# Attention units of a graph and attention kernel, with scores, row maximum and exponential one slot further ahead

### What does this kernel compute?

```python
# layer 0: MLP, dense graph attention, MLP, masked graph attention
out = relu(x @ mlp1_w + mlp1_b);   r = out
out = elu(gat(relu(out), None, W_fc, a_fc)) + r          # gat ends in an elu of its own
out = relu(out @ mlp2_w + mlp2_b); r = out
out = relu(elu(gat(relu(out), adj, W_hand, a_hand)) + r)
x = layernorm(x + out)
# layer 1: attention with 4 heads of 32, masked by adj
q, k, v = (x @ w.T + b for each)                          # heads of 32
scores = q @ k.T / sqrt(32);  scores = where(adj == 0, -inf, scores)
out = softmax(scores) @ v @ wo.T + bo
x = layernorm(x + out)
```

### What does the change do?

`SHIFT` and `AHEAD` grow by one, the exponential goes by `AHEAD`, and V moves one slot. The sum u - SHIFT + AHEAD stays the same, so scores, row maximum and exponential of a unit keep their slot number, and its transpose, the copy of it, the products and everything placed by `late` come one slot later. On VectorE the copy of V moves ahead of `residual0`, since both are now in slot 27.

```diff
-    SHIFT = 25
-    AHEAD = 2
+    SHIFT = 26
+    AHEAD = 3
...
-    X1T_AT, Q_AT, K_AT, V_AT = 18, 19, 20, 26
+    X1T_AT, Q_AT, K_AT, V_AT = 18, 19, 20, 27
...
@@ ScalarE, slot
-                b, n = unit(m + 1)
+                b, n = unit(m + AHEAD - 1)
                 if b is not None:
                     exponentials(b, n)
...
@@ VectorE, slot
+                if there(t) and u == V_AT:
+                    values(t)
+                if there(h):
                     for c in range(NC):
                         if u == Z_AT[c]:
                             residual0(h, c)
...
-                    if u == V_AT:
-                        values(t)
```

### Where does the old version spend its time?

How to read it: one execution, slowest core, us unless ns; L and a number is a source line. 1 busy time by engine, 2 the same in 40 slices (tenths; PEclk the granted TensorE clock), 3 DMA queues, 4 the chain that set the end, 5 groups by cost and what they waited for, 6 DMA issues and landing times.

```text
span 1341.6 us, 21859 instructions
## 1 busy us (share of the span) xinstructions
PE 1149.5 (86%) x8330; PEld 895.3 (67%) x8330; DVE 865.0 (64%) x2168; ACT 842.1 (63%) x1297; POOL 49.1 (4%) x40
## 2 busy tenths in 40 slices
PE   7888988899888998899887988889988898878784
PEld 5767667776677766767676766767667676745452
DVE  4766566766857568665767668575676656675552
ACT  1452585477835786457854778357863588666863
POOL 0001000010000000010000100001000100010000
PEclk9999999899999999999998999999999998987998
DMA  5000200010000210002000110002100020002000
GB/s 183 7 26 1 79 1 1 1 46 27 24 1 1 56 40 1 1 1 72 24 1 1 44 28 25 1 1 56 40 1 1 1 56 25 1 1 56 9 1 16
DMA packets 37542, 32.14 MB, mean 24 GB/s; under 512 B 3648, under 2 KB 30272, under 8 KB 37440
## 3 DMA queue, kind: packets, MB, share of 16 engines
q1 hardware_dynamic: 37440, 30.75, 8.2%
HBM read 13.96 MB, written 4.19 MB: 14 GB/s over the span
## 4 chain that ended last, share of the span: by engine, by line
PE 64%; DVE 18%; ACT 9%; issue 9%; DMA 0%; POOL 0%; DVEq 0%; SPq 0%; ACTq 0%; POOLq 0%
PE px L348 14%; PE pturn L450 13%; PE po L464 8%; PE px L396 7%; PE pscore L441 5%; DVE sm L1041 5%; ACT pt L771 3%; DVE pw L909 3%; PE px L323 2%; DVE pw L936 2%; PE px L366 2%; PE px L316 2%; PE px L337 2%; PE px L422 2%; ACT pw L721 1%
## 5 line engine op out<-in xcount | busy, mean ns | idle before, releaser
L1041 DVE CUSTOM_DVE_ANT_0 sm<-pscore,mask 128x1024 f32<-128x1024 f32 x256 | 312.8, 1222 | 325.5 <-PE pscore L441 213.9
L771 ACT ACTIVATE pt<-pturn 128x1024 f32<-128x1024 f32 x256 | 261.4, 1021 | 290.3 <-PE pturn L450 289.9
L450 PE MATMUL pturn<-ident,sm 128*128 128x128 f32 x2048 | 277.2, 280 | 57.2 <-ACT pt L771 56.7
L450 PEld LDWEIGHTS pturn<-ident,sm 128*128 128x128 f32 x2048 | 239.7, 144 | 101.6 <-issue 90.3
L763 ACT ACTIVATE sm<-sm,nb 128x1024 f32<-128x1024 f32 x256 | 292.6, 1143 | 1.5 <-DVE nb L1045 1.5
L348 PE MATMUL px<-hx,pw 128*128 128x257 f32 x1024 | 253.3, 396 | 20.1 <-DVE att L971 12.2
L348 PEld LDWEIGHTS px<-hx,pw 128*128 128x128 f32 x1024 | 197.3, 198 | 68.0 <-DVE att L971 15.3
L441 PE MATMUL pscore<-kst,qst 96*128 96x512 f16 x512 | 157.1, 388 | 9.5 <-DVE mx L1041 9.0
L396 PEld LDWEIGHTS px<-h2x,pw 128*128 128x128 f32 x1024 | 131.2, 201 | 14.2 <-DVE pw L936 8.9
L396 PE MATMUL px<-h2x,pw 128*128 128x129 f32 x1024 | 135.2, 285 | 6.1 <-DVE pw L936 5.5
L464 PE MATMUL po<-pt,vs 128*32 128x256 f32 x2048 | 120.8, 389 | 1.2 <-ACT pt L771 1.2
(11 more groups left out here) (129 smaller groups left out, 1143.6 us busy)
## 6 DMA issues: line engine op xcount, KB each, us to landing
el<-in_x SPq DMA_DIRECT2D x8, 512.0 KB, 4.1
pt<-in_adj SPq DMA_DIRECT2D x1, 4096.0 KB, 14.9
xin<-in_x SPq DMA_DIRECT2D x8, 512.0 KB, 4.1
qst<-xin SPq DMA_DIRECT2D x32, 128.0 KB, 2.7
kst<-rrep SPq DMA_DIRECT2D x32, 128.0 KB, 2.6
out_y<-on SPq DMA_DIRECT2D x16, 256.0 KB, 2.2
qst<-xin SPq DMA_DIRECT2D x32, 64.0 KB, 2.2
kst<-rrep SPq DMA_DIRECT2D x32, 64.0 KB, 2.0
```

The costliest lines, as they stand in the source:

```text
L450: last = nc.tensor.transpose(pturn[:, jt * P:(jt + 1) * P], sm[:, n % NS, jt * P:(jt + 1) * P], ident[:, :])
L771: nc.scalar.activation(pt[:, buffer, tile_of_pair, :], pturn[:, :], ACT.Copy).then_inc(s_kept.sem, 1)
L1041: nc.vector.tensor_tensor_reduce(out=sm[:, n % NS, :], in0=pscore[:, :], in1=mask[:, n // H, :], scale=1.0, scalar=-3.0e38, op0=ALU.add, o ...
```

### What were the times without the change?

| | |
|---|---|
| median of 3 runs | 1347.96 us (1342.93 to 1348.02) |
| profiled execution, its time | 1343.36 us |
| its span | 1341.6 us |
| TensorE busy | 1149.5 us, 86% |
| TensorE weight loads | 895.3 us, 67% |
| VectorE busy | 865.0 us, 64% |
| ScalarE busy | 842.1 us, 63% |
| mean granted TensorE clock | 0.962 |
| chain that ended last | TensorE 64%, VectorE 18%, ScalarE 9%, issue 9% |

### Did it help?

The kernel now needs 4.2% more time.

The changed kernel takes 1402.11 us (median of 4 runs, 1398.22 to 1406.51) against 1345.46 us before: ratio 1.0422, 95% interval 1.0381 to 1.0463. It is slower, as forecast, but by 57 us where 6 to 9 were forecast, outside the range of 1338 to 1370 us.

What follows compares the result with a forecast made beforehand. TensorE, busy 86% of the span, was taken to set the pace, with its idle waits able to move the time. 1348 - 28 + 39 = 1359 us, given as 1354, range 1338 to 1370; slower by over 0.5% had chance 0.48.

Steps and rivals of the forecast that it cites:

- the losing side of the sum: Slot 26 idle 25 us, `oT` copy on ScalarE 5, slot 18 wait 7, tail 2: together plus 39 us.
- That the lead buys nothing: Transposes also wait for the previous unit's `pturn` copy behind an earlier exponential, so an exponential one slot older removes nothing.
- The 20 us gained at the head output transposes: Their 3.5 us wait for the `oT` copy behind eight weight operations goes: about 6 cycles times 3.4 us, minus 20.
- The 8 us gained by products in slot 2 instead of 1: Moving the 3.66 us products lets VectorE start its masking earlier, perhaps minus 8 us.
- The wait in slot 26 behind the ELU exponentials: With products and V gone, TensorE idles about 3.6 us in each of 7 cycles until ScalarE copies `pturn`: plus 25 us.
- The wait in slot 18 for the normalised rows: Their transposes, no longer behind products, wait for the 2.14 us normalisation: plus 7 us.
- The 5 us for ScalarE's `oT` copy: The copy lands where ScalarE sets the pace: plus 5 us.
- The end: The tail gets one slot more: plus 2 us.
- The discount: Slack behind some losses takes them up, so the likeliest time is 1354 us, not the summed 1359.

### Why was the prediction right in direction and wrong in size?

**The main cause.** The kernel works through the graphs in cycles of 32 slots. With SHIFT up by one, the transposes, the products with V, V itself and the output stages stand one slot later against the graph layers, and in four places of each cycle (slots 14, 18, 22 to 23 and 26) TensorE then waits where that work used to cover another engine, or where an output stage meets a slow slot of ScalarE. A full cycle went from 157.2 to 164.1 us (mean of cycles 3 to 7). When the shift alone was kept and the extra lead of scores, row maximum and exponential taken back, the kernel took 1394.65 us, with 1402.11 for the whole change and 1344.47 before. With lead and shift both kept, three of the four places were mended by four edits (the second ELU one slot later, V's products one slot earlier again, the first half's layer norm ahead of its store one slot earlier again, and ScalarE's copy of the turned outputs ahead of the ELU exponentials); the kernel then took 1344.43 us, ratio 1.0002. So the loss is a sum of collisions in known slots.

**The step that failed.** It is the losing side of the sum: 39 us were forecast, 37 of them over 7 cycles or 5.3 us per cycle, and 12.5 us per cycle were measured, with more at the end. Its places were mostly right; the terms were too small, and one was missing.

**That the lead buys nothing: right.** The argument was that the transposes of a unit also wait for the copy of the previous unit out of the single `pturn`, which ScalarE makes behind the exponential of the slot before. Before and after, what TensorE waited for ahead of these transposes was that copy (56.7 and 75.2 us); without the lead it was 75.6 us.

**The 20 us gained at the head output transposes: right, and undersized.** They waited up to 3.5 us for a copy behind eight weight operations; that wait went from 23.2 to 2.4 us in all, and slots 9 to 12 fell by 5.3 us per cycle. What was missing in the term is that the work behind the old wait had also run at the lower clock: 1.08 us for four transposes that now take 0.63, then 3.92 us for 26 matmuls that otherwise take 3.07.

**The 8 us gained by products in slot 2 instead of 1: wrong.** Slot 1 fell by 3.9 us and slots 2 to 4 rose by 3.8; slots 0 to 4 together fell by 0.2 us per cycle.

**The wait in slot 26 behind the ELU exponentials: right in place, undersized.** Predicted were 3.6 us in each of 7 cycles; measured were a wait of 3.95 us and then transposes of 1.94 in place of 1.04 us and products of 5.18 in place of 3.66. The granted clock was 0.50, the lower level, in the 2 us right behind the wait. That second price, 2.4 us each time, was in no term of the sum. The Trainium skill, "TensorE: Matmul & The Clock Gate", section "What's actually happening", says that a gate passes either half or all of the clock pulses according to how busy the array has been of late; by that rule, the trace agrees (0.50 behind the idle stretch, 1.00 once TensorE had been kept at work). When useless transposes filled the wait, the products took 3.66 us again and the kernel got faster, 1395.07 us, by doing more. Moving the second ELU by a slot left a wait of 1.82 us, behind which the products still took 4.91 us; the kernel took 1386.46 us.

**The wait in slot 18 for the normalised rows: right in place, undersized.** Forecast were 7 us in all, 1.0 per cycle; slots 17 to 20 lost 2.3 us per cycle, from a wait of 1.97 us and, in three cycles of five, the slower clock behind it (transposes 1.75 us in place of 1.04).

**The layer norm ahead of the store, and the queue of the DMAs: missed.** The layer norm that ends a stored half came one slot later on ScalarE, behind ELU exponentials. The output store waits for it, and the DMAs that stack the next graph's queries and keys are behind that store in SyncE's order, while the scores that need the stack kept their slot: they waited 10.7 us in all, where before they did not wait. The same 1.63 us on ScalarE made the transposes of the next slot wait 0.89 us for its copy. The prediction had no term for either. Of the parts mended alone this was the largest: with that layer norm put back the kernel took 1378.81 us, 23 us less. How the 23 us divide between the DMA queue and ScalarE no run separates; with the extra lead taken back, the wait for the stack was gone and the 0.89 us stayed, and slots 21 to 24 took 18.4 us, against 20.1 with the change and 17.3 before.

**The 5 us for ScalarE's `oT` copy: undersized.** The sum had 5 us, without a slot, for this copy landing where ScalarE sets the pace. The first half's copy came behind the ELU exponentials of slot 13, and the projection of slot 14 waited for it 21.9 us in 8 times, where before it waited 0.8 us. A wait of 1.99 us in the same slot went away with it, so slots 13 to 16 lost 1.6 us per cycle. With the copy put ahead of those exponentials the kernel took 1391.81 us, 10 us less.

**The end: undersized.** Forecast were 2 us for one more slot. From the last row maximum to the end it took 34.3 us in place of 27.0, and the interval in which no new graph comes in lost 17.2 us, where a full cycle lost 6.9. In it, slots 9 to 12 gained nothing (19.3 us before, 19.4 after), slots 17 to 20 lost 5.7 us, and slots 0 to 4 lost 4.4 us, with a wait of 3.75 us ahead of the transposes of slot 2. Less other work to cover a wait is a likely reason; no run tests it.

**The discount: the wrong step of judgement.** The sum was 1359 us and 1354 was given, on the thought that slack behind the losses would take some up. Some of that is there: in slots 13 to 16 a new wait of 3.06 us cost 1.6 us, and in slots 17 to 20 less was lost than the wait and the slower work behind it add up to (3.7 us by the rows of one cycle, of which 2.9 were lost in that cycle). But the waits stood in their slots in cycle after cycle, and the slower clock added 2.4 us each time in slot 26 alone. Five losses too small or absent (slots 14, 18, 22 to 23, 26 and the end) and the 8 us gain that did not come make up more than the distance from 1354 to 1402; the gain of 5.3 us per cycle, where 20 us in all were forecast, took some back. How the 7 us between the kernels with and without the lead divide is not settled; the wait for the stacked keys (10.7 us) is in it, but slots 13 to 16 also took 26.0 us in place of 24.3 in three of five cycles without the lead.

### What carries over to other kernels?

A change that delays one half of a software pipeline is to be read as a move of every stage of that half, DMA queues included: list what each moved block covered in its old slot, and what it stands behind in the new one. Before giving an operation more lead, look whether its consumer waits for something else in the same engine's order; if so the lead may be worth nothing, as here. A wait of TensorE of some 2 to 4 us can cost more than itself, by the slower matmuls behind it: read these from the rows, as behind some such waits nothing got slower. Where the wait can't be removed, real work moved into it can pay twice.

### What did the runs show of the hardware?

A wait of 1.82 us was followed by products of 4.91 us and one of 3.95 us by products of 5.18, where they otherwise take 3.66; windows behind the longer one show a granted clock of 0.50 and then 0.69. Transposes and products together lost 2.4 us behind the longer wait and 1.6 us behind the one of half its length. Adding 3.00 us of transposes with a useless result into the longer wait brought the granted clock to 1.00 behind it and slots 25 to 31 down by 2.4 us.

The same wait ahead of the same work does not always bring the slower clock. In one execution of the changed kernel, slot 15 of two cycles:

```profile
588.00 2.00 PE L348 MATMUL px<-hx,pw 128*128 128x257 f32 x8 [2.20 <-DVE att L971]
...
749.59 3.37 PE L348 MATMUL px<-hx,pw 128*128 128x257 f32 x8 [2.20 <-DVE att L971]
```

And behind the wait of 3.06 us in slot 14, from 741.40 to 745.00 us, the granted clock was 1.00. So a repair in one slot can show or hide a slow stretch in another, and the figures of single slots above hold for the mean of their cycles only.
